# GpSimd waits for the second group's query weights ahead of its first adapter load

### What does this kernel compute?

```python
def _L0_xattn_ref(x, context, mask, Wq, Wkv, Wproj, bproj):
    q = (x @ Wq).reshape(B, N, H, d).transpose(0, 2, 1, 3)
    kv = (context @ Wkv).reshape(B, M, 2, H, d)
    k = kv[:, :, 0].transpose(0, 2, 1, 3)
    v = kv[:, :, 1].transpose(0, 2, 1, 3)
    attn = jnp.einsum('bhnd,bhmd->bhnm', q, k) * scale
    attn = jnp.where(mask[:, None, :, :], neg, attn)
    attn = softmax1(attn)
    out = jnp.einsum('bhnm,bhmd->bhnd', attn, v)
    out = out.transpose(0, 2, 1, 3).reshape(B, N, C)
    return out @ Wproj + bproj
def _L0_ffn_ref(x, W, b, ids, weights):
    out = jnp.einsum('k,kod,bsd->bso', weights, W[ids], x)
    return out + jnp.einsum('k,ko->o', weights, b[ids])
x = x + jnp.tanh(g_xattn[0]) * _L0_xattn_ref(_layernorm(x, axis=-1), ctx_1024, mask_BxSxS2_bk0, ...)
x = x + jnp.tanh(g_ffn[0]) * _L0_ffn_ref(_layernorm(x, axis=-1), ...)
```

### What was edited?

GpSimd gets one more wait, ahead of the loop that issues the adapter loads: for the transfer of the queries' weights of group 1.

```diff
             for t in range(T):
                 invert_deviation(t)
             pool.wait_ge(index_ready, 1)
+            pool.wait_ge(wq_in[1], 16)
             for k in range(NK):
                 load_adapter(k)
                 if k == 1:
```

### Where does the old version spend its time?

The page is one execution under the profiler, slowest core; times in us unless marked ns, Lnnn a source line. Parts: engine busy times, 40 slices in busy tenths (PEclk is TensorE's granted clock), DMA queues, the critical chain, the costliest instruction groups (busy, mean ns, idle before and its releaser), DMA issues.

```text
span 100.6 us, 941 instructions; the slowest of 8 cores (96.8 to 100.6 us)
## 1 busy us (share of the span) xinstructions
PE 80.9 (80%) x332; PEld 40.2 (40%) x332; DVE 57.9 (58%) x86; ACT 31.3 (31%) x41; POOL 40.5 (40%) x45
## 2 busy tenths in 40 slices
PE   4984099949299999999899689947990469999990
PEld 3752099719243334332341222403430315455670
DVE  2357500000985479509797899999999993202211
ACT  5037014110739009320295099400000354320100
POOL 2273877770000099900000003999305599900000
PEclk9999957999999999999999999999999999999999
DMA  2979899999999999999610000000000000022041
GB/s 33 297 191 122 260 423 397 292 251 293 213 320 238 287 326 309 378 355 381 290 46 0 0 10 0 0 0 0 0 0 0 0 0 0 0 104 103 1 156 53
DMA packets 4067, 15.42 MB, mean 153 GB/s; under 512 B 472, under 2 KB 856, under 8 KB 2784
## 3 DMA queue, kind: packets, MB, share of 16 engines
q0 software_dynamic: 1184, 8.41, 25.0%
q1 hardware_dynamic: 2736, 6.82, 23.8%
q10 hardware_dynamic: 144, 0.15, 0.6%
HBM read 14.32 MB, written 1.05 MB: 153 GB/s over the span
## 4 chain that ended last, share of the span: by engine, by line
PE 41%; DVE 25%; another core or an unknown queue 13%; DMA 7%; issue 5%; POOL 3%; ACT 1%; SPq 1%; DVEq 0%; POOLq 0%
PE b L641 11%; PE b L477 10%; DMA x_sb<-in_x 7%; DVE adapter L386 5%; DVE quarter_max L351 5%; PE sc L641 3%; PE sc L511 3%; DVE z_x L369 3%; PE b L495 3%; PE sc L501 3%; POOL rstd L195 2%; DVE bn L343 2%; PE b L538 2%; DVE z_sums L366 2%
## 5 line engine op out<-in xcount | busy, mean ns | idle before, releaser
L351 DVE TRANSPOSE_TENSOR_REDUCE quarter_max<-sc 128x64 f32<-128x2048 f32 x4 | 9.3, 2316 | 20.0 <-remote 13.4
L233 POOL TENSOR_TENSOR adapter<-adapter 128x2048 f32<-128x2048 f32 x2 | 9.0, 4518 | 19.4 <-ACT adapter L273 19.3
L477 PE MATMUL b<-xt,wq_sb 128*128 128x512 f32 (+1 forms) x40 | 15.4, 522 | 0.0
L386 DVE SCALAR_TENSOR_TENSOR adapter<-adapter,mix 128x1024 f32<-128x1024 f32 x8 | 13.9, 1774 | 0.0
L641 PE MATMUL b<-adapter,ht 128*128 128x512 f32 (+1 forms) x32 | 11.1, 489 | 1.0 <-ACT ht L329 1.0
L256 ACT ACTIVATE xn<-x_sb,shift,rstd 128x512 f32<-128x512 f32 x6 | 4.9, 814 | 19.7 <-POOL shift L197 19.7
L195 POOL TENSOR_TENSOR rstd<-var_eps,minus_half 128x1 f32<-128x1 f32 x8 | 6.5, 816 | 8.4 <-DVE var_eps L347 8.3
L477 PEld LDWEIGHTS b<-xt,wq_sb 128*128 128x128 f32 x40 | 7.3, 198 | 5.0 <-issue 4.6
L552 PE MATMUL b<-wp_sb,o_sb 128*128 128x512 f32 x16 | 7.6, 606 | 1.9 <-DVE o_sb L375 1.9
L189 POOL DMA_INDIRECT adapter<-in_ffn_w,w_index x8 | 7.7, 968 | 2.1 <-issue 2.1
L284 ACT ACTIVATE probs<-sc 128x1024 f32<-128x1024 f32 x8 | 7.8, 1022 | 1.2 <-PE sc L522 1.2
(11 more groups left out here) (74 smaller groups left out, 103.7 us busy)
## 6 DMA issues: line engine op xcount, KB each, us to landing
x_sb<-in_x SPq DMA_DIRECT2D x4, 256.0 KB, 4.9
wq_sb<-in_wq SPq DMA_DIRECT2D x4, 256.0 KB, 15.0
wv_sb<-in_wv SPq DMA_DIRECT2D x1, 1024.0 KB
wp_sb<-in_wproj SPq DMA_DIRECT2D x1, 1024.0 KB, 10.8
wk_sb<-in_wk SPq DMA_DIRECT2D x1, 768.0 KB
out<-x_sb SPq DMA_DIRECT2D x3, 256.0 KB, 2.0
ctx_t<-in_context SPq DMA_DIRECT2D x1, 256.0 KB, 6.9
wk_sb<-in_wk SPq DMA_DIRECT2D x1, 256.0 KB, 9.3
```

Source lines behind the costliest of these rows:

```text
L233: nc.gpsimd.tensor_tensor(adapter[4][:], adapter[4][:], adapter[k][:], ALU.add).then_inc(pool_mixed, 1)
L351: nc.vector.tensor_reduce(quarter_max[:, :, 0:TB], sc[:].rearrange("p h (b i) -> p h b i", i=BLOCK), AX.X, ALU.max, apply_transpose=True). ...
L386: nc.vector.scalar_tensor_tensor(out=adapter[0][:, part], in0=adapter[k][:, part], scalar=mix[:, k:k + 1], in1=adapter[0][:, part], op0=AL ...
L477: last = mm(dst, wq_sb[:, (g * KB + k) * P:(g * KB + k + 1) * P], xt[:, k, tokens], start=(k == 0), stop=(k == KB - 1))
```

### What were the times without the change?

| | |
|---|---|
| time, median of 3 runs | 103.76 us (102.36 to 104.55) |
| profiled execution's own time | 102.58 us |
| its span on the slowest core (core 5) | 100.6 us |
| spans of the eight cores | 96.8 to 100.6 us |
| TensorE busy (share of the span) | 80.9 us (80%) |
| VectorE, GpSimd, ScalarE busy | 57.9, 40.5, 31.3 us |
| bytes of the direct queue, of the indirect queue | 6.82 MB, 8.41 MB |
| mean busy share of the DMA engines, 12 to 45 us | 0.92 to 1.05 |
| moved at 12 to 15, 15 to 18, 18 to 21, 21 to 24 us | 424, 382, 287, 251 GB/s |

### Faster or slower?

The kernel now needs 3.8% more time.

| | before | changed |
|---|---|---|
| time, median | 103.06 us (4 runs, 101.83 to 104.55) | 106.14 us (4 runs, 105.56 to 106.31) |
| ratio of times | | 1.038, 95% interval 1.027 to 1.049 |
| profiled execution: own time, span of its slowest core | 102.58 us, 100.6 us (core 5) | 106.31 us, 104.2 us (core 1) |
| spans of the eight cores | 96.8 to 100.6 us | 97.7 to 104.2 us |
| second group's queries' weights in, by core | 13.1 to 15.5 us | 13.1 to 15.6 us |

The kernel became slower by 3.8%; the medians differ by 3.1 us, or 3.0%. Landings are times of the transfers' last recorded semaphore updates in the trace.

A forecast was written before the change was run, and what follows sets the result against it. Up to about 50 us the transfers were taken to bound the kernel, with the engines meeting them in order. 103.8 us plus 2.7 us, for exponentials delayed behind a later adapter 0, gave 106.5 us, range 102.3 to 110.

The forecast's parts named there:

- The adapters are held back by some 6 us: GpSimd's adapter loads: first issue moves from 11.72 us to about 17.5 us, when the second group's query weights should be in.
- a landing at 28.5 us: Direct queue: the one known landing, 20.5 us after issue, taken for the third group's weights, issued at 8.0 us.
- Adapter 0 takes 13.9 us and lands at 30 to 31.5 us: Adapter 0's load: shortest recorded load time taken as its own; issued at 17.5 us it lands near 30 to 31.5 us.
- So the exponentials start 2 to 3.4 us late, behind adapter 0: ScalarE scales adapter 0 before the first group's exponentials; its landing after about 28.1 us delays them 2 to 3.4 us.
- VectorE's adapter 1 points the same way: VectorE needs adapter 1 by about 31.5 us, ahead of the second group's maxima; also points to delay, no separate size.
- TensorE's chain behind has little room: TensorE's work behind the exponentials: nearly all of their 2 to 3.4 us delay reaches the end.
- The strongest way to the other side: First maxima, 2.3 us after the scores: fewer transfers give it back, adapter 0 lands fast, 101 us; faster by over 2%: 0.15.

### Why the prediction came out, and what it had wrong

It gave 106.5 us and the chip 106.14. The direction was right: a later start of the adapter loads costs time, and little of it is made up. That the size agreed to 0.4 us is in good part luck, since the delay, the landing of adapter 0 and the path from there to the exponentials all came out otherwise.

The main cause of the loss is that the new wait moves the whole run of GpSimd's nine back-to-back issues: it ends at 25.1 to 27.3 us and not at 22.1 to 22.6. In the slowest core of the profiled execution TensorE's completions, the semaphore updates that tell the others of its finished matmuls, were held: they stayed unseen until after that end. The keys of groups 1 to 3 ended at 25.2 us, their semaphore update came at 29.8, and the first exponentials began at 32.3 us, 2.2 later than in the slowest core before; held cores of the kernel before were let go at 24.1 to 25.0. Where the first two adapters were issued ahead of the same wait, the run of issues ended at 22.2 to 23.0 us again and the kernel took 102.2 us. Two changes to the kernels show that held completions alone can cost this much. With four small gathers put behind the adapters of the kernel before, and no other load moved, it went from 103.8 to 110.7 us, with spans of 104.7 to 106.7 us on the held cores and 97.4 to 100.0 on the others. With the readers of adapters 0 and 1 moved out of the way, the changed kernel took 107.6 us with one run of issues and 102.3 with three.

The second cause is what the prediction named, adapters that come later than they are asked for. With the issues in three runs and the readers as they were, no core was held by more than 0.41 us and the changed kernel still took 105.0 us. In its own profiled execution the second slowest core, whose keys and maxima were not held, had a span of 103.3 us, 0.9 less than the slowest. How the 3 us divide between the two is not shown.

- **The adapters are held back by some 6 us.** This step was too large: it was 2.5 to 5.2 us. The second group's weights were in at 13.1 to 15.5 us before the change already, not at 20.5. I spread the queue's bytes evenly up to a landing at 28.5 us, but the adapters' first packet moved only at 15.5 to 16.6 us, past these weights. And the landing was misread: the 20.5 us from issue to landing is the fourth group's (9.2 to 29.8 us), not the third's.
- **Adapter 0 takes 13.9 us and lands at 30 to 31.5 us.** This step failed. It landed at 22.4 to 25.7 us (last recorded updates). The 13.9 us is not adapter 0's: its landing on that core is not fully recorded and is left out of the smallest, median and largest. It is adapter 1's (issued 13.16, in at 27.1). On cores of the kernel before where all is recorded, adapter 0 took 11.2 to 12.5 us; in the changed kernel, behind fewer transfers, 8.4 to 9.7. Its landing moved by 1.3 us in the mean.
- **So the exponentials start 2 to 3.4 us late, behind adapter 0.** This step failed as a mechanism. In the slowest core they did start late (32.31 against 30.14 us), but through the held completion: adapter 0 was in at 24.6 us, and ScalarE came to it only at 30.3. On seven cores they began at 24.4 to 27.7 us, no later than in the kernel before (24.9 to 30.1). With just as late adapters and GpSimd's issues on time (the bias loaded earlier in the kernel before), the median was 104.3 us against 104.0, though the lowest run was 2.4 us above the other's lowest.
- **VectorE's adapter 1 points the same way.** It did, in size 1.4 us of landing. With a collision that the prediction did not have (VectorE's two adds took 3.6 to 4.5 us beside GpSimd's bias adds, not 2.4 to 2.9) it set the second maxima on the seven cores that were not held there, but with the bias adds put behind those maxima the kernel still took 106.3 us.
- **TensorE's chain behind has little room.** Right. From the second maxima to the third it took 11.1 to 11.3 us in the kernel before and on six cores of the changed one; on the two others 12.4 and 12.8, with the granted clock at half for 3.4 us after an idle TensorE. On the second slowest core that lost 1.6 us, and its second maxima had been no later than in the slowest core before (33.8 against 34.0 us).
- **The strongest way to the other side** named the first maxima that VectorE took 2.3 us after the scores' end, and laid it to crowded DMA engines that a later issue would relieve. Of the 2.3 us, 2.1 were a held completion (the update came at 25.04 us, 2.5 us after GpSimd's last issue ended). Later issues prolong such holds and do not relieve them. The right rows were read for the wrong mechanism.

What stays open is why completions are held, and on which cores. The kernel before had executions of 105 to 109 us as well, of which no trace is kept; whether longer holds made them is not known. Breaking the run of issues also moved GpSimd's bias adds off VectorE's, so the 105.0 us are without that collision too.

### What carries over to other kernels?

When an engine's wait ends well past the recorded end of what it waits for, with no releaser named, compare the time with what other engines were doing across the gap, here GpSimd's issues, before it is laid to memory traffic. A wait in front of a series of indirect loads moves the whole series, and with it whatever hangs on its end. A pause inside the series, a wait for adapter 0's landing ahead of adapter 5, removed the holds here: the kernel before took 102.1 us with it, a ratio of 0.990 (0.985 to 0.995). A smallest, median or largest landing covers only the transfers whose record is complete: check which one it is against the reader's start before it is carried into a sum.

### What did the runs show of the hardware?

Held completions, updates of TensorE's that came over 1 us after the recorded end of their matmul, were in all eight traces in which GpSimd issued nine or more indirect loads, 1.2 us apart, with no pause of more than 1.2 us, and in none of the three in which pauses of 3.1 to 7.5 us broke the series. In each trace the cores held lay on one die, now the first and now the second. Holds of 4 us and more ended 1.1 to 4.0 us after the last issue's end; some shorter ones ended ahead of it. The granted clock was 1.00 when they began, and on several cores, idle by then, it had fallen to half when they ended. The record of semaphore updates has gaps in that stretch on the held cores (of adapter 0's sixteen updates, core 4 of the kernel before has four), so the recording itself may have a part in the holds; no run tells. The Trainium skill, "NOTIFIC — the notification-queue block", section 7.1, says that the block's internal pipeline pushes back on its producers rather than lose a record inside the block; no run here shows whether that is what happened.

From a GpSimd issue of the first adapter load to its first packet it took 4.3 to 4.9 us in the kernel before and 2.8 to 4.7 in the changed one.

Two VectorE adds of 128 x 1,024 from SBUF took 2.44 to 2.48 us by themselves and 3.6 to 4.5 us beside GpSimd's bias adds in the changed kernel. On core 3 GpSimd's four adds in turn took 6.90 us, and not the 4.96 (1.24 each) of core 1, where VectorE began no such add until the last of them. The Trainium skill, "SBUF — State Buffer", section "SBUF: two separate sides", says that a VectorE operation with two SBUF inputs and a GpSimd operation that reads SBUF lock each other out for a whole instruction. This case's traces agree: each side lost 1.9 to 2.0 us on core 3, no more than a wait of one operation of the other side (1.24 us) at each of VectorE's two adds.
